# Moving the third batch's h and projections into the first batch's mixer steps

## The edit

Batch index 2 is the third batch. Its h (`ln1_h`) moves on VectorE from behind the y part of batch 1 to ahead of the gating of the first batch's second step, right behind the pair sum of batch 1 and its low part. Its transposes `A` and both projections `Q` move on TensorE from batch 1's steps to between the first batch's third expansion, its first contraction and its fourth expansion; the order of the two banks is swapped. Its mean squares move from VectorE to ScalarE (`rms_prep`, made general). The y part of batch 1 now stands ahead of the first batch's fourth gating. The weight splits on GpSimd and ScalarE and the load of the third batch's rows are rearranged to fit.

```diff
--- before.py
+++ after.py
@@ -492,13 +492,13 @@
             store_rows(0)
             load_x_again(0)
             chunks(12, 13)
+            sp.wait_ge(rows_stored[0], 16)
+            load_rows1(2)
             sp.wait_ge(h_done, TPB * 2)
             load_x(at(3))
             chunks(14)
             chunks(15)
             chunks(16)
-            sp.wait_ge(rows_stored[0], 16)
-            load_rows1(2)
             chunks(17)
             store_rows(1)
             store_rows(2)
@@ -654,19 +654,18 @@
             qk_scale(1)
             split(8)
             pool.wait_ge(ww_sum, 2)
-            split(9, 10)
+            split(9)
             low(s_step(0, 0), 0)
-            split(11)
+            rms_scale(at(2))
+            split(10, 11)
             low(s_step(0, 1), 1)
-            split(12, 13)
+            split(12)
             low(s_step(0, 2), 2)
-            split(14)
+            split(13, 14)
             low(s_step(0, 3), 3)
-            pool.wait_ge(h_done, TPB * 3)
             b = 1
             split(15, 16, 17)
             low(s_step(b, 0), 0)
-            rms_scale(at(2))
             ln2_scale(0)
             pool.wait_ge(h2_done, TPB)
             low(s_step(b, 1), 1)
@@ -826,13 +825,14 @@
                     se.wait_ge(v_out, t + 1)
                     se.activation(ww_parts[t][0], tok[:, 0, t, D:3 * D], ACT.Copy).then_inc(ready, 1)
 
-            def rms_prep_second():
-
-                se.wait_ge(hsq_ready, 2 * TPB)
-                se.activation(ms[:, 1, :], hsq[:, 1, :], ACT.Copy, scale=1.0 / D, bias=EPS_RMS).then_inc(ms_ready, 1)
-                se.wait_ge(ms_ready, 2)
+            def rms_prep(B):
+
+                b, p = B[0], B[2]
+                se.wait_ge(hsq_ready, TPB * (b + 1))
+                se.activation(ms[:, p, :], hsq[:, p, :], ACT.Copy, scale=1.0 / D, bias=EPS_RMS).then_inc(ms_ready, 1)
+                se.wait_ge(ms_ready, b + 1)
                 for s, f in enumerate((4 * EPS_RMS, EPS_RMS)):
-                    se.activation(ems[:, 1, :, s], ms[:, 1, :], ACT.Copy, scale=f).then_inc(ems_ready, 1)
+                    se.activation(ems[:, p, :, s], ms[:, p, :], ACT.Copy, scale=f).then_inc(ems_ready, 1)
 
             def yT_hi_first():
 
@@ -942,7 +942,7 @@
             tanh_q_first()
             h_squares(at(1), [1])
             kv_first()
-            rms_prep_second()
+            rms_prep(at(1))
             rows_part(1)
             qk_part(at(1), 0, 0)
             split(7)
@@ -961,29 +961,32 @@
             high(s_step(0, 0), 0)
             split(11)
             tanh_q_part(at(1))
+            h_squares(at(2))
+            rms_prep(at(2))
+            hT_hi_part(at(2))
+            tanh_s(0, 2)
             high(s_step(0, 1), 1)
-            tanh_s(0, 2)
-            split(12, 13, 14)
+            split(12)
             high(s_step(0, 2), 2)
+            qk_part(at(2), 0, 1)
+            v_out_part(at(2), 0, 1)
+            split(13)
+            qk_part(at(2), 1, 0)
+            v_out_part(at(2), 1, 0)
+            split(14)
             tanh_s(0, 3)
             split(15)
             high(s_step(0, 3), 3)
             split(16)
             yT_hi_part(at(1))
-            h_squares(at(2))
             b = 1
             tanh_s(b, 0)
             split(17)
-            hT_hi_part(at(2))
             high(s_step(b, 0), 0)
             tanh_s(b, 1)
             split(18)
-            qk_part(at(2), 0, 0)
-            v_out_part(at(2), 0, 0)
             high(s_step(b, 1), 1)
             split(19)
-            qk_part(at(2), 1, 1)
-            v_out_part(at(2), 1, 1)
             tanh_s(b, 2)
             exp_part(at(2))
             high(s_step(b, 2), 2)
@@ -1394,20 +1397,19 @@
             tanh_gate(0, 0)
             ww_lo_part(at(1))
             gate_up(0, 0)
+            ln1_h(at(2))
             gated_s(0, 1)
+            hT_lo_part(at(2))
+            gated_s(0, 2)
             cum_part(at(1))
             rec_part(at(1), 0)
-            gated_s(0, 2)
             rec_part(at(1), 1)
+            y_part(at(1))
             gated_s(0, 3)
-            y_part(at(1))
-            ln1_h(at(2))
             yT_lo_part(at(1))
             b = 1
             x1_part(at(0), acc_d)
             gated_s(b, 0)
-            hT_lo_part(at(2))
-            rms_prep(at(2))
             ln2_stats(at(0))
             ln2_scaled(at(0))
             gated_s(b, 1)
@@ -1745,23 +1747,23 @@
             S(0, 1, TPB * 2)
             T(at(1))
             S(0, 2, None)
+            A(at(2))
             O(0, 0)
-            S(0, 3, None)
+            Q(at(2), 0, 1, s_step(0, 1) + 1)
+            Q(at(2), 1, 0, s_step(0, 2) + 1)
+            S(0, 3, TPB * 2 + 1)
             O(0, 1)
             O(0, 2)
             Y(at(1))
             O(0, 3)
             b = 1
-            S(b, 0, None)
-            A(at(2))
+            S(b, 0, TPB * 2 + 2)
             S(b, 1, None)
-            Q(at(2), 0, 0, s_step(b, 0) + 1)
             O(b, 0)
-            Q(at(2), 1, 1, s_step(b, 1) + 1)
-            S(b, 2, TPB * 2 + 1)
+            S(b, 2, None)
             O(b, 1)
             N(0)
-            S(b, 3, TPB * 2 + 2)
+            S(b, 3, None)
             T(at(2))
             O(b, 2)
             G(0, 0)
```

## The computation

```python
h = layernorm(x) * (1 + ca) + sa                  # per batch rows from silu(c) @ wmod
qkv = rms(h) @ w_qkv.T;  q, k, v = split(qkv)
q, k = rms(q), rms(k)
w = exp(k)
y = sigmoid(q) * cumsum(w * v) / (cumsum(w) + 1e-6)
u, g = split(y @ w_swiglu.T)                      # 1024 hidden each
x = x + ga * (h + (u * silu(g)) @ w_out.T)
h = layernorm(x) * (1 + cb) + sb
x = x + gb * ((silu(h @ w_gate.T) * (h @ w_up.T)) @ w_down.T)
```

## Where the time went without the edit

| | us |
|---|---|
| time, median of 3 runs | 647.88 (647.66 to 648.04) |
| the profiled execution's own time | 647.52 |
| its span | 645.8 |
| TensorE busy (PE) | 638.3, 99% |
| VectorE busy (DVE) | 529.4, 82% |
| GpSimd busy (POOL) | 305.5, 47% |
| ScalarE busy (ACT) | 297.1, 46% |

### One profiled run, no edit

The page is one execution under the profiler, slowest core; times in us unless marked ns, Lnnn a source line. Parts: engine busy times, 40 slices in busy tenths (PEclk is TensorE's granted clock), DMA queues, the critical chain, the costliest instruction groups (busy, mean ns, idle before and its releaser), DMA issues.

```text
span 645.8 us, 14256 instructions
## 1 busy us (share of the span) xinstructions
PE 638.3 (99%) x5117; PEld 620.0 (96%) x5117; DVE 529.4 (82%) x944; ACT 297.1 (46%) x684; POOL 305.5 (47%) x263
## 2 busy tenths in 40 slices
PE   9999999999999999999999999999999999999997
PEld 6789999999999999999999999999999999999997
DVE  6798889788788888879788788888879888587465
ACT  6766644353534535354353534435354353533222
POOL 5685854444445444354454444444445444434320
PEclk9999999999999999999999999999999999999999
DMA  8454023242312424132242313324132142213100
GB/s 324 158 153 132 2 66 99 74 123 69 86 57 70 111 73 119 37 87 73 73 122 73 92 46 73 106 73 122 38 99 57 57 106 57 61 31 73 43 24 19
DMA packets 48703, 54.26 MB, mean 84 GB/s; under 512 B 5568, under 2 KB 29952, under 8 KB 48672
## 3 DMA queue, kind: packets, MB, share of 16 engines
q1 hardware_dynamic: 48672, 53.88, 29.1%
HBM read 39.34 MB, written 14.52 MB: 83 GB/s over the span
## 4 chain that ended last, share of the span: by engine, by line
PE 92%; DVE 4%; POOL 2%; issue 1%; ACT 1%; DVEq 0%; ACTq 0%; POOLq 0%
PE bank L1494 17%; PE bank L1495 17%; PE bank L1496 17%; PE bank L1519 9%; PE bank L1520 9%; PE bank L1521 9%; PE bank L1597 3%; PE bank L1599 3%; PE bank L1598 3%; POOL a_lo L551 1%; PE bank L1714 1%; PE bank L1709 1%; PE bank L1719 1%; PE bank L1628 1%; POOL w_lo L345 1%
## 5 line engine op out<-in xcount | busy, mean ns | idle before, releaser
L551 POOL TENSOR_TENSOR a_lo<-act,a_hi 128x512 fp32r<-128x512 f32 x123 | 165.0, 1342 | 230.4 <-ACT a_hi L725 226.6
L725 ACT ACTIVATE a_hi<-act 128x512 fp32r<-128x512 f32 x127 | 80.1, 631 | 214.5 <-DVE act L1055 214.5
L1494 PE MATMUL bank<-yT_hi,w_hi 128*128 128x256 f32 x512 | 143.7, 281 | 1.5 <-DVE yT_lo L1195 1.1
L1495 PE MATMUL bank<-h2T_lo,w_hi 128*128 128x256 f32 x512 | 143.4, 280 | 0.0
L1496 PE MATMUL bank<-h2T_hi,w_lo 128*128 128x256 f32 x512 | 143.1, 280 | 0.0
L1494 PE MATMUL bank<-h2T_hi,w_hi 128*128 128x256 f32 x512 | 143.0, 279 | 0.0
L1495 PE MATMUL bank<-yT_lo,w_hi 128*128 128x256 f32 x512 | 143.0, 279 | 0.0
L1496 PE MATMUL bank<-yT_hi,w_lo 128*128 128x256 f32 x512 | 142.8, 279 | 0.0
L1519 PE MATMUL bank<-w_hi,a_hi 128*128 128x256 f32 x496 | 139.4, 281 | 0.3 <-POOL a_lo L551 0.2
L1520 PE MATMUL bank<-w_lo,a_hi 128*128 128x256 f32 x496 | 139.5, 281 | 0.0
L1521 PE MATMUL bank<-w_hi,a_lo 128*128 128x256 f32 x496 | 139.4, 281 | 0.0
(11 more groups left out here) (161 smaller groups left out, 1078.7 us busy)
## 6 DMA issues: line engine op xcount, KB each, us to landing
rows<-mod_rows SPq DMA_DIRECT2D x30, 256.0 KB, 3.8
stage<-weights SPq DMA_DIRECT2D x27, 256.0 KB, 5.0
h_blocks_dram<-stage SPq DMA_DIRECT2D x104, 64.0 KB, 1.9
stage<-h_blocks_dram SPq DMA_DIRECT2D x26, 256.0 KB, 3.2
hx<-x SPq DMA_DIRECT2D x16, 256.0 KB, 4.0
x_again<-x SPq DMA_DIRECT2D x16, 256.0 KB, 3.8
out<-x SPq DMA_DIRECT2D x15, 256.0 KB, 2.1
y_blocks_dram<-stage SPq DMA_DIRECT2D x52, 64.0 KB, 1.8
```

The source lines that it names most:

```text
L551: pool.tensor_tensor(a_lo[:, s, :], act[:, s % NACT, :], a_hi[:, s, :].bitcast(F32), ALU.subtract).then_inc(alo_ready, 1)
L725: se.activation(a_hi[:, s, :], act[:, s % NACT, :], ACT.Copy).then_inc(ahi_ready, 1)
L1494: pe.matmul(out, w_hi[:, c:c + P], hi, start=k == 0, stop=False)
L1495: pe.matmul(out, w_hi[:, c:c + P], lo, start=False, stop=False)
```

## Measured

Run time went up by 1.1%.

| | before | after |
|---|---|---|
| time, median, us | 647.96 (647.66 to 648.13) | 654.76 (654.22 to 656.21) |
| ratio to before | | 1.0109, 95% interval 1.0091 to 1.0126 |
| the profiled execution: own time, span, us | 647.52, 645.8 | 654.22, 652.4 |

The changed kernel is 6.8 us slower. The spans of the two profiled executions differ by 6.6 us.

A forecast was written before the change was run, and what follows sets the result against it. The matrix engine was taken to bound the kernel; 647.9 - 0.6 (gaps hidden) + 0.7 (late a_lo) + 0.5 (wait for ww_lo) = 648.5 us. It predicted 648.4 us, between 646.8 and 650.2 us.

The forecast's parts named there:

- Only the start-up can change.: Whole kernel: the matrix engine is busy for all of 200 to 600 us, so only the start-up can change.
- The short waits of the matrix engine: Start-up, around 44 to 52 us: 0.58 us of idle time, of which at most 0.57 us can be won.
- the wait ahead of the second batch's first expansion: Matrix engine, start-up: 0.37 us of idle time, counted among what the change can win.
- the one in front of the fourth contraction: First batch: wait of 0.20 us; a_lo lands about 0.7 us after the matrix engine is ready, about 0.5 us more.
- x1 and ww_lo: VectorE, start-up: x1 moves from 49.6 to about 54.5 us, ww_lo some 1 us late, cumulative-sum matmul waits 0.5 us.
- 3.6 us caught up: VectorE behind x1: it has shed only about 2.6 us of work and 1 us of waits.
- 0.4 us of slack: Before the change, ww_lo ended at 66.4 us, 0.4 us ahead of the cumulative-sum matmul at 66.85 us.
- The sum: Whole kernel: 647.9 - 0.6 + 0.7 + 0.5 = 648.5 us, with 648.4 us given as the prediction.
- the 0.57 us to be won: Matrix engine, start-up: the most the change can win, from the gaps of 0.20 and 0.37 us.

## Afterwards

### Why the prediction was wrong

**Main cause of the outcome.** The change made the kernel 6.8 us slower. 3.8 us of it come from the loop, which the change leaves alone: it put three small mean-square operations into ScalarE's list ahead of the loop, and with that ScalarE's loop of 250 instructions lies otherwise against the blocks in which its instructions are fetched. At its two jumps back ScalarE stood still for 3.15 and 3.29 us with nothing to wait for, the matrix engine fell back by 1.9 us at each, and an instruction queue moved 25 packets instead of 15, two of them of 8 KB during the first standstill. The other 2.4 us come from the start-up. With three one-column copies added at that place to the kernel before, and nothing else, it took 651.56 us instead of 647.82 (3.7 us); with the same three copies behind the loop it took 647.98 us. With the mean squares taken back to VectorE the changed kernel had no such idle time and took 651.99 us. That the place of the loop counts is shown; that the standstill is a fetch of instructions is borne out by the packets, and the size of the blocks and why VectorE's loop of 375 instructions is spared stay open.

The Trainium skill states in "Runtime: NRT & Kernel Launch", section "Instruction fetch mechanics", that a taken branch (here the jump back) whose target is outside the engine's small instruction window makes it wait for a DMA fetch. The runs agree: some 3.2 us at each such jump. The same section gives blocks of 16 KiB, 256 instructions; for ScalarE the runs do not bear that size out: the extra packets are of 8 KB, and with 128 instructions added ahead of the loop, in one execution, there was no idle time, as with none added.

**"Only the start-up can change."** This is the step that failed: the prediction put the loop's part at nothing, and it was 3.8 us. It took that from the matrix engine being busy for all of 200 to 600 us. That says that the loop has no slack to win; it does not say that it can't lose. After the change the same stretch shows 397.62 us busy instead of 400.00 and 32 matmuls fewer.

**The short waits of the matrix engine.** The prediction let the wait ahead of the second batch's first expansion (0.37 us) vanish, and it did. It let the one in front of the fourth contraction grow from 0.2 to about 0.7 us; it grew to 0.48 us. It did not have the new wait of 0.34 us in front of the second batch's first contraction.

**x1 and ww_lo.** x1 is the first batch's sum behind its mixer, and ww_lo the low part of the third batch's operand, for which its cumulative-sum matmul waits; both are made by VectorE. That x1 would be done at about 54.5 us instead of 49.6 was right: 54.87 us. The prediction then let ww_lo be 1 us late and the cumulative-sum matmul wait 0.5 us; ww_lo was 3.0 us late (69.42 against 66.43 us) and the matmul waited 1.78 us. This term was mis-sized. Its own figures, 4.9 us late less 3.6 us caught up less 0.4 us of slack, already give 0.9 us and not 0.5. Behind x1 VectorE then caught up 2.3 us where 3.6 had been counted: it shed 1.9 us of work (hT_lo 0.6; mean squares 1.3, of which one operation 1.16) and not 2.6, and 1.0 us of waits as counted, but one of its small operations, var, took 1.02 us where it took 0.17, while it ran beside a GpSimd subtraction and until that ended. Filling its idle time ahead of yT_lo with the fourth batch's statistics cut the matmul's wait to 0.89 us and the time by 1.5 us, to 653.2 us (by 0.85 us between the two profiled executions, both at a full clock), which shows that VectorE's lateness there is a cost of the change. The idle time itself comes from the order: the projections stand ahead of the fourth expansion, so the first batch's last contraction, on which x1 waits, ends later: the first operation of x1 starts at 52.54 instead of 47.30 us.

**The sum.** 0.35 us in the very first weights (a wait of 0.4 us for a DMA, which shows in two of the four traces of kernels with the moved projections and in none of those without), 2.4 us in the start-up and 3.8 us in the loop make the 6.6 us between the spans, to within 0.1 us. Of the 2.4 us the waits named above make 2.0 us: 1.78, 0.28 and 0.34 us more and 0.37 us less. The start-up was forecast at +0.6 us. Even without the stalls, with the mean squares back on VectorE and at a full clock, the changed kernel took 650.97 us, more than the 650.2 us that the prediction named as its upper end. With the mean squares back on VectorE and the statistics in its idle time as well the kernel took 650.3 us, still 2.5 us above the one before, so the moved projections do not pay even without the stalls.

### What to carry to other kernels

A full matrix engine in a loop bounds what can be won there, not what can be lost: adding or removing instructions ahead of a loop moves the loop in its engine's instruction stream, and on ScalarE three of them cost 3.7 us here. So count each engine's instructions ahead of the loop and in it whenever work moves between engines, and read idle time marked "issue" at the jumps and the packets of the instruction queues. Moving matrix work forward to hide a short wait moves back everything that hangs on the matmuls behind it; compare the 0.57 us to be won with the slack of what follows, here 0.4 us at ww_lo. Two cheap paddings, one ahead of the loop and one behind, tell such a shift from a change in the work.

### What the runs showed of the hardware

- ScalarE's loop of 250 instructions ran without idle time at the jump with 152 and with 280 instructions ahead of it, and lost 3.0 to 3.3 us at each jump with 155. VectorE's loop has 375 instructions and shows no such wait; why stays open.
- Three of four executions of the kernel with the mean squares back on VectorE, and two of four of the changed one, have a mean granted clock of 0.997. In the profiled one of them the clock went to half for some 3 us right behind the matrix engine's wait of 1.8 us, and the execution of that kernel at a full clock was 1.0 us faster. The changed kernel's profiled execution had the same wait and kept the full clock. The Trainium skill, "TensorE: Matmul & The Clock Gate", Part 1, has the clock gated by how busy the engine has been of late, to half its rate; the rows agree with the half (0.50), though not every execution fell.
- VectorE operations that take 0.17 and 0.87 us took 1.02 and 1.92 us when they ran beside one of GpSimd's 1.3 to 1.6 us subtractions (var at 57.35 us in the changed kernel, with GpSimd's a_lo from 57.06 to 58.34 us; the two on hx at 61.38 us with the statistics moved, with a_lo from 61.40 to 63.01 us). Both ended only when that subtraction had ended. The kernel before has it too: one of the moved mean-square operations took 1.16 us at 52.46 us, beside an a_lo from 52.29 to 53.60 us, where its twin behind it took 0.15. Not every operation beside a subtraction is drawn out: the one at 57.07 us, ahead of that var, took its usual 0.25 us. A few small operations moved in time can so cost VectorE a microsecond, or save it one.
